# First layer of a two-layer block worked in two halves of the tokens after its attention, with squares on ScalarE and chunk states added during the linear attention

### What does this kernel compute?

```python
x = L0_attn_x                                  # (4, 1024, 128)
xn = _layernorm(x)
s = _L0_attn_ref(xn, ...)
g = _silu(_L0_ffn_ref(xn, W_fc, ln_w, ln_b, W_proj))
x = x + s * g
xn = _layernorm(x)                             # second layer
s = _L1_attn_ref(xn, wq, wk, wv, wo)           # 16 heads of 64
g = _silu(_L1_ffn_ref(xn, w_gate, w_up, w_down))   # inputs and weights through an fp4 grid
x = x + s * g

def _L0_attn_ref(x, ...):                      # W = C = 128, 16 heads of 8
    xn = _ln(x, g1, b1)
    attn_out = _swa(xn, Wqkv_a, bqkv_a, Wp_a, bp_a)    # sliding window
    ssm_out = _linattn(xn, Wqkv_s, bqkv_s, Wo_s, bo_s) # linear attention
    mixed = (attn_out + ssm_out) @ Wo + bo
    x1 = x + mixed
    h = _ln(x1, gm, bm)
    mlp = gelu(h @ W1 + b1m) @ W2 + b2m
    return x1 + mlp

def step(carry, inp):                          # linear attention, chunk by chunk
    S, z = carry
    qi, ki, vi = inp
    A = einsum('bhce,bhde->bhcd', qi, ki) * tril
    num = einsum('bhce,bhef->bhcf', qi, S) + einsum('bhcd,bhdf->bhcf', A, vi)
    den = einsum('bhce,bhe->bhc', qi, z) + A.sum(-1)
    o = num / (den[..., None] + 1e-06)
    S = S + einsum('bhce,bhcf->bhef', ki, vi)
    return ((S, z + ki.sum(2)), o)

def _L0_ffn_ref(x, W_fc, ln_w, ln_b, W_proj):  # ternary weights
    layernorm(gelu(x @ ternary(W_fc).T)) * ln_w + ln_b, then @ ternary(W_proj).T
```

### What was edited?

Behind the attention each job now covers one half of the tokens (4 tiles, 512 columns) and one PSUM bank, and its begin waits for the jobs before it on the banks it uses. The projection of the first half starts after the seventh chunk of the linear attention has been issued. The squares of the hidden layernorm are computed on ScalarE two tiles at a time in the passes n = 1 to 4, and its normalisation is split: tiles 0 to 3 on ScalarE, 4 to 7 on VectorE. The other two layernorms take their squares on ScalarE with the mean as bias and a sum as by-product, in place of VectorE's subtract, multiply and reduce. GpSimd adds one chunk state per chunk during the linear attention and copies `lin_rd` at a later point; it runs 7 fp4 steps ahead of the second layer's reciprocal roots (before: 10), and the reciprocal roots of the mlp's layernorm stand ahead of the fp4 steps (before: after three of them). ScalarE drains `x1T`, and the selection of queries stands ahead of the key projections.

```diff
@@ -68,11 +68,13 @@
     + [(f"QT{t}", "av"[t % 2], (t + 1) % 4) for t in range(4)]
     + [("xnT", "v", 1), ("v0", "v", 3), ("v1", "v", 2),
 
-     ("sumT", "a", 0), ("fT_0", "a", 1), ("mixed", "v", 2), ("fT_1", "a", 3), ("fT_2", "a", 0), ("fT_3", "a", 1),
-     ("ffn", "a", 3), ("hT", "a", 2)]
-    + [(f"w1_{f}", "a", (0, 1, 3, 2)[f]) for f in range(FB)] + [("mlp", "v", 0)]
-
-    + [("x1T", "v", 2)]
+     ("sumT0", "a", "b4"), ("mixed0", "v", "b0"), ("sumT1", "a", "b5")]
+    + [("fT_00", "a", "b1"), ("fT_10", "a", "b2"), ("mixed1", "v", "b3"), ("fT_20", "a", "b6"), ("fT_30", "a", "b7")]
+    + [(f"fT_{f}1", "a", ("b1", "b2", "b6", "b7")[f]) for f in range(FB)]
+    + [("ffn0", "a", "b4"), ("ffn1", "a", "b5"), ("hT0", "a", "b0"), ("hT1", "a", "b3")]
+    + [(f"w1_{f}0", "a", ("b1", "b2", "b6", "b7")[f]) for f in range(FB)]
...
 
-def before_on_pair(k):
-
-    return max((i for i in range(k) if JOBS[i][2] == JOBS[k][2]), default=None)
+def banks_of(k):
+
+    where = JOBS[k][2]
+    return (int(where[1]),) if isinstance(where, str) else (2 * where, 2 * where + 1)
+
+
+def before_on_banks(k):
+
+    last = {max((i for i in range(k) if n in banks_of(i)), default=None) for n in banks_of(k)}
+    return sorted(last - {None})
...
 
+            def rstd_half(k, a):
+                at = slice(4 * a, 4 * a + 4)
+                pool.wait_ge(*stat_in(0, k + 1))
+                pool.tensor_tensor(st[:, 3, at], st[:, 2, at], mhalf[:, 0:4], ALU.pow).then_inc(rstd_out.sem, 1)
+
...
@@ -578,10 +598,11 @@
                                        cst[:, C_KLE:C_KLE + P].unsqueeze(1).broadcast_to([P, GH, P]), ALU.mult)\
                         .then_inc(win_own.sem, 1)
 
-                def state_sums():
-                    pool.wait_ge(*kv_out(b, 2))
-                    pool.tensor_copy(state[:, 1, :], tmp[:, 0, :]).then_inc(state_step.sem, 1)
-                    for n in range(2, T):
+                def state_sum(n):
+                    if n == 1:
+                        pool.wait_ge(*kv_out(b, 2))
+                        pool.tensor_copy(state[:, 1, :], tmp[:, 0, :]).then_inc(state_step.sem, 1)
+                    else:
                         pool.wait_ge(*state_step(b, n - 1))
                         pool.tensor_tensor(state[:, n, :], state[:, n - 1, :], tmp[:, n - 1, :], ALU.add)\
...
@@ -601,31 +622,35 @@
                         .then_inc(lin_own.sem, 1)
 
                 for n in range(T + 1):
-                    if n == T - 1:
-                        pool.wait_ge(*den_rec(b, 1))
-                        pool.tensor_copy(lin_rd, z1[:, P:2 * P].rearrange("p (t h) -> p t h", h=H0).unsqueeze(3)
-                                         .broadcast_to([P, T, H0, E0])).then_inc(den_wide.sem, 1)
                     if n < T:
                         pad_values(n)
                     for u in range(4 * n - 3, 4 * n + 1):
                         if 0 <= u < 4 * T:
                             win_mask(u)
+                        if u == 4 * (T - 1) - 3:
+                            pool.wait_ge(*den_rec(b, 1))
+                            pool.tensor_copy(lin_rd, z1[:, P:2 * P].rearrange("p (t h) -> p t h", h=H0).unsqueeze(3)
+                                             .broadcast_to([P, T, H0, E0])).then_inc(den_wide.sem, 1)
                     if 2 <= n < T:
                         mask_queries(n - 2)
                     if n == 5:
                         pool.wait_ge(*scan_out(b, 1))
                         pool.tensor_tensor(z2[:, :], z0[:, :], qf[:, :], ALU.mult).then_inc(den_in.sem, 1)
-                    if n == 6:
-                        state_sums()
                 for n in range(5):
                     lin_values(n)
+                state_sum(1)
                 for n in range(T):
                     lin_mask(n)
+                    if n + 2 < T:
+                        state_sum(n + 2)
                     if n < 2:
                         mask_queries(n + 6)
-                    if n + 5 < T:
-                        lin_values(n + 5)
-                rstd(b, 2, hst[:, 4, :], hst[:, 3, :])
+                    if 5 <= n + 4 < T:
+                        lin_values(n + 4)
+                    if n == 5:
+                        rstd(b, 2, hst[:, 4, :], hst[:, 3, :])
+                for a in range(2):
+                    rstd_half(3 + a, a)
                 pick = [cst[:, C_PICK + k:C_PICK + k + 1] for k in range(2)]
                 fown = [0]
...
@@ -680,13 +705,10 @@
 
 
                 for n in range(FP4_STEPS):
-                    if n == 3:
-                        rstd(b, 3, st[:, 3, :], st[:, 2, :])
-                    if n == 10:
-                        rstd(b, 4, st[:, 3, :], st[:, 2, :])
-
-
-                        pool.wait_ge(*xn_ready(b, 4))
+                    if n == FP4_BEFORE:
+                        for a in range(2):
+                            rstd_half(5 + a, a)
+                        pool.wait_ge(*xn_ready(b, 6))
                         own_blocks(xnq, xn).then_inc(xnq_ready, 1)
                         pool.wait_ge(xnq_ready, 1)
...
@@ -805,51 +827,94 @@
                     act.activation(am[(4 * n + 3) % 8].rearrange("p j r -> p (j r)"), bank(3), ACT.Copy)\
                        .then_inc(lin_raw.sem, 1)
+                def hidden_squares(t):
+                    ins = act.activation(h_sq[t], hid[:, t, :], ACT.Square, bias=hst[:, 1, t:t + 1],
+                                         accum_out=hst[:, 2, t:t + 1])
+                    if t == T - 1:
+                        ins.then_inc(hid_sq.sem, 1)
+                def hidden_norm(t):
+                    act.activation(hid[:, t, :], hid[:, t, :], ACT.Identity, bias=hst[:, 0, t:t + 1],
+                                   scale=hst[:, 4, t:t + 1]).then_inc(hid_norm_a.sem, 1)
+                def drain_sumT(a):
+                    full(f"sumT{a}")
+                    act.activation(sumT[:, a * 512:(a + 1) * 512], jflat(f"sumT{a}"), ACT.Identity, bias=bsum[:, 0:1])\
+                       .then_inc(by_a.sem, 1)
                 for n in range(T):
                     lin_copy(n)
                     for t in range(2 * n, min(2 * n + 2, T)):
                         act.wait_ge(*fc_full(b, t + 1))
                         act.activation(hid[:, t, :], bank(4 + t % 2), ACT.Gelu, accum_out=hst[:, 0, t:t + 1])\
                            .then_inc(fc_gelu.sem, 1)
...
+                    if 1 <= n < 5:
+                        act.wait_ge(*hid_mean(b, n))
+                        for t in range(2 * n - 2, 2 * n):
+                            hidden_squares(t)
+                    if n == 6:
+                        act.wait_ge(*hid_shift(b, 1))
+                        hidden_norm(0)
+                    if n == 7:
+                        drain_sumT(0)
+                        for t in range(1, 4):
+                            hidden_norm(t)
+                def drain_fT(f, a):
+                    full(f"fT_{f}{a}")
+                    act.activation(hidT[:, f, a * 512:(a + 1) * 512], jflat(f"fT_{f}{a}"), ACT.Identity,
                                    bias=vec[:, V_LNB + f:V_LNB + f + 1],
                                    scale=vec[:, V_LNW + f:V_LNW + f + 1]).then_inc(by_a.sem, 1)
...
+                def ln_squares(k, src):
+                    act.wait_ge(*ln_mean(b, k + 1))
+                    for t in range(4 * (k % 2), 4 * (k % 2) + 4):
+                        ins = act.activation(tmp[:, t, :], src[:, t, :], ACT.Square, bias=st[:, 1, t:t + 1],
+                                             accum_out=st[:, 6, t:t + 1])
+                    ins.then_inc(ln_sq.sem, 1)
+                drain_sumT(1)
+                ln_squares(0, s0)
+                for f in range(FB):
+                    drain_fT(f, 0)
+                ln_squares(1, s0)
+                for f in range(FB):
+                    drain_fT(f, 1)
                 act.wait_ge(wstage_in, 16 * 6)
                 for dst, func in ((fa, ACT.Abs), (fs, ACT.Sign)):
                     for src, at in wstage:
                         ins = act.activation(dst[:, at], src, func)
                     ins.then_inc(fp4_abs, 1)
...
+                for a in range(2):
+                    full(f"ffn{a}")
+                    act.activation(gate[:, 4 * a:4 * a + 4, :], jtiles(f"ffn{a}"), ACT.Silu).then_inc(by_a.sem, 1)
+                for a in range(2):
+                    full(f"hT{a}")
+                    act.activation(xaT[:, a * 512:(a + 1) * 512], jflat(f"hT{a}"), ACT.Identity,
+                                   bias=vec[:, V_BM:V_BM + 1], scale=vec[:, V_GM:V_GM + 1]).then_inc(by_a.sem, 1)
+                for a in range(2):
+                    for f in range(FB):
+                        full(f"w1_{f}{a}")
+                        act.activation(h1T[:, f, a * 512:(a + 1) * 512], jflat(f"w1_{f}{a}"), ACT.Gelu,
+                                       bias=vec[:, V_B1M + f:V_B1M + f + 1]).then_inc(by_a.sem, 1)
```

(182 more changed lines are left out.)

104 lines of the change are left out of this document (17 added, 87 removed).

### What does the profiler show before the change?

How to read it: one execution, slowest core, us unless ns; L and a number is a source line. 1 busy time by engine, 2 the same in 40 slices (tenths; PEclk the granted TensorE clock), 3 DMA queues, 4 the chain that set the end, 5 groups by cost and what they waited for, 6 DMA issues and landing times.

```text
span 446.5 us, 7090 instructions; the slowest of 8 cores (441.2 to 446.5 us)
## 1 busy us (share of the span) xinstructions
PE 361.2 (81%) x2687; PEld 247.4 (55%) x2687; DVE 261.2 (58%) x388; ACT 223.2 (50%) x611; POOL 245.0 (55%) x181
## 2 busy tenths in 40 slices
PE   0089697778887799887762878999999899998995
PEld 0046565566665555557461445666665567565573
DVE  1625866747457237658845247557577865676343
ACT  1338376645436444653610276666567754755530
POOL 4390164556449635357975994893002995599300
PEclk9999756786568689999995899899999999999998
DMA  7600400000000000000000000000000000000000
GB/s 182 178 0 0 145 1 1 1 1 1 1 0 2 1 0 4 1 0 2 0 1 0 0 0 1 0 1 2 0 1 1 1 0 1 1 1 2 1 0 25
DMA packets 3826, 6.33 MB, mean 14 GB/s; under 512 B 528, under 2 KB 2896, under 8 KB 3536
## 3 DMA queue, kind: packets, MB, share of 16 engines
q1 hardware_dynamic: 3216, 4.67, 3.9%
q10 hardware_dynamic: 576, 1.20, 1.0%
HBM read 5.61 MB, written 0.26 MB: 13 GB/s over the span
## 4 chain that ended last, share of the span: by engine, by line
PE 64%; DVE 16%; ACT 9%; POOL 4%; issue 4%; DMA 2%; DVEq 0%; POOLq 0%; ACTq 0%
PE pair L1360 49%; PE pair L1690 7%; PE pair L1459 4%; DMA xs<-x 2%; DVE probs L1127 2%; POOL st L527 1%; ACT probs L868 1%; DVE tmp L1002 1%; PE pair L1381 1%; DVE pair L1113 1%; DVE nmx L1120 1%; ACT big L818 1%; POOL probs L577 1%; DVE nm L1252 1%; DVE sumT L1000 1%
## 5 line engine op out<-in xcount | busy, mean ns | idle before, releaser
L1252 DVE TENSOR_REDUCE nm<-pair 128x1 f32<-128x1024 f32 (+3 forms) x64 | 49.7, 817 | 26.1 <-PE pair L1360 26.0
L768 ACT ACTIVATE probs<-pair,nmx 128x128 f32<-128x128 f32 x128 | 45.2, 384 | 17.6 <-DVE nmx L1120 17.5
L675 POOL TENSOR_SCALAR fp_w<-fp_a 128x704 f32<-128x704 f32 (+2 forms) x20 | 43.2, 2159 | 1.8
L659 POOL TENSOR_TENSOR fp_a<-fp_a,qsc 128x704 f32<-128x704 f32 (+2 forms) x4 | 5.9, 1486 | 59.2 <-DVE qsc L1026 36.9
L577 POOL TENSOR_TENSOR probs<-probs,cst 128x512 f32<-128x512 f32 x17 | 21.6, 1270 | 28.3 <-ACT probs L759 24.7
L1459 PE MATMUL pair<-cst,probs 128*128 128x128 f32 x128 | 27.8, 356 | 6.4 <-DVE probs L1127 4.3
L868 ACT ACTIVATE probs<-pair,nm 128x1024 f32<-128x1024 f32 (+3 forms) x32 | 25.1, 791 | 11.2 <-DVE nm L1252 11.1
L868 ACT ACTIVATE pb<-pair,nm 128x1024 f32<-128x1024 f32 (+3 forms) x32 | 25.1, 793 | 9.6 <-DVE nm L1252 9.6
L768 ACT ACTIVATION_READ_ACCUMULATOR probs<-pair,nmx 128x1 f32 x128 | 28.6, 224 | 0.0
L1360 PE MATMUL pair<-kT_hi,qT_hi 64*128 64x512 f32 (+1 forms) x96 | 20.8, 428 | 8.0 <-ACT pb L868 3.6
L1459 PEld LDWEIGHTS pair<-cst,probs 128*128 128x128 f32 x128 | 18.1, 178 | 13.6 <-issue 13.4
(11 more groups left out here) (284 smaller groups left out, 994.4 us busy)
## 6 DMA issues: line engine op xcount, KB each, us to landing
wts<-wtab SPq DMA_DIRECT2D x1, 1216.0 KB, 13.5
hw<-head_w SPq DMA_DIRECT2D x1, 1024.0 KB, 6.5
cst<-ctab ACTq DMA_DIRECT2D x1, 523.0 KB, 13.7
xs<-x SPq DMA_DIRECT2D x1, 512.0 KB, 8.9
wv<-wv_t SPq DMA_DIRECT2D x1, 512.0 KB, 5.0
wo<-wo_t SPq DMA_DIRECT2D x2, 256.0 KB, 5.9
wts<-wtab ACTq DMA_DIRECT2D x1, 384.0 KB, 13.8
row<-rtab ACTq DMA_DIRECT2D x1, 256.0 KB, 14.0
```

Source lines behind the costliest of these rows:

```text
L675: flink(pool.tensor_scalar((fz0 if n == 3 else fz1)[:, 0:size], fa_, op, None, ALU.is_gt))
L768: ins = act.activation(pr[u % 3][:, j, :], S[:, j, P:2 * P], ACT.Exp, bias=nmx[:, u % 4, j:j + 1], accum_out=den[:, u // 4 % 2, h:h + 1])
L1252: dve.tensor_reduce(nm1[:, i % 2, h, j:j + 1], scores_of(j, h), X, ALU.max, negate=True).then_inc(s_max, 1)
```

### How long did it take before?

| what | value |
|---|---|
| median of 3 runs | 446.92 us |
| profiled execution, slowest core | 448.3 us, span 446.5 us |
| spans of the 8 cores | 441.2 to 446.5 us |
| PE / PEld busy | 361.2 / 247.4 us |
| DVE / ACT / POOL busy | 261.2 / 223.2 / 245.0 us |
| granted clock, 140 to 160 us and 230 to 246 us | 0.66 and 0.66 |
| granted clock, 160 to 230 us | 1.00 |
| PE busy, 230 to 246 us | 4.03 of 16 us |
| PE busy, 260 to 300 us | 35.14 of 40 us |

### What did the forecast say?

Behind the linear attention a serial chain, not TensorE's work, was taken to bound the kernel. The terms 7.6 + 3 + 4 + 1 - 2 = 13.6 us gave 433.3 us, predicted as 433 us, range 427 to 440.

### What happened to the run time?

Faster: a run takes 2.5% less time than it did.

The changed kernel takes 436.59 us (median of 4 runs, 436.07 to 437.87) against 447.71 us before: ratio 0.9753, 95% interval 0.9721 to 0.9784. It lies 3.6 us above the forecast of 433 us and inside its range, 427 to 440. The profiled run took 436.07 us with a span of 434.2 us.

The account below looks back on a forecast made before the run.

Parts of the forecast that it names:

- That the stage is a serial chain: Behind the linear attention: a serial chain bounds the kernel, with products taking 21.9 us of 42.1 us.
- The gaps between the products: Before the w1 products (3.2 us) and before the mlp (1.3 us): waits should shrink by about 3 us.
- ffn 4 us earlier against the end of the attention: Hidden squares and norms done earlier, and first projection under the last chunk, let ffn start some 4 us earlier.
- The tail behind the mlp: Gating, layernorm, transpose and drain before the projection: from 15.6 to about 8 us, only the second half's part exposed.
- State sums: Moving GpSimd's 3.12 us of state sums away from a crowded place gives about 1 us.
- Squares between the chunks: In the linear attention: squares between the chunks delay ScalarE's copies, costing about 1 us.
- the 1 us that had been set aside for GpSimd's steps: GpSimd ends its seven fp4 steps near when the second layer's roots are wanted, costing about 1 us.

### Why was the prediction right?

The kernel went from 447.7 to 436.6 us; 433 us had been forecast, with 427 to 440. The main cause is that in the serial stage behind the attention the work of one half of the tokens now runs under the other half's. With the same instructions in the same order, but every step made to wait for both halves of the one before, the kernel took 450.6 us, 14.0 us more and slightly more than before the change; the stretch from the last value product to the first scores of the second layer went from 50.1 back to 63.8 us (65.5 before). In that run ScalarE's order costs something of its own: its squares then hold up the drains that ffn needs, and the stretch up to ffn took 16.3 us where even the kernel before took 14.4. Another 2.4 us of it are ffn products at a granted clock of 0.50 behind the new waits (9.98 instead of 7.61 us). So 14 us is an upper bound for the overlap, and 4.5 us, what the three stages behind ffn lost without the clock's part, an estimate of the least. With one wait alone put back, VectorE beginning with the first half of the mlp only when the second was done, the stretch grew by 1.6 us.

The other parts bound it from the other side. Of the 15.4 us that the stretch lost, the early hidden norm carries 3.1 us (put back, the stretch took 53.2 us), and the squares on ScalarE and the state sums nothing that shows. The 12.3 us left belong to the halves and to what was reordered with them: the first projection under the last chunk, the query selection ahead of the keys, the drain of the transposed tokens on ScalarE. No run parts these. Nor was the kernel before held up by its ten fp4 steps of GpSimd ahead of the roots, where the changed one has seven: GpSimd had ended them and stood idle for 6.67 us when the roots were wanted at 238.32 us. They had only slowed one VectorE pass there, 2.37 in place of 1.23 us.

Term by term:

- **That the stage is a serial chain, and TensorE's work doesn't bound it.** Right. TensorE's busy time hardly moved (361.2 to 359.0 us), and the chain lost 15.4 us.
- **The gaps between the products, 3 us.** Right: from ffn to w1 and from w1 to mlp 1.5 us each.
- **ffn 4 us earlier against the end of the attention, by the early hidden norm and first projection.** Right: 4.7 us. With squares, root and norm of the hidden layernorm put back to the end of the attention and behind it the kernel took 439.8 us, and 2.6 of these 4.7 us were gone. What the first projection gave was not tried alone.
- **The tail behind the mlp from 15.6 to about 8 us.** Mechanism right, size off. It went to 10.9 us in the slowest core (4.9 us less from first mlp product to projection, where 7.6 had been forecast). Nearly all of the missing 3 us is VectorE beside GpSimd's fp4 steps: one pass took 2.42 instead of 0.69 us and an instruction on 4 elements 1.70 instead of 0.17. With four in place of seven steps ahead of the roots both ran at their short times and the stretch fell by another 3.3 us, from 18.2 to 14.9. The forecast had priced GpSimd only by when its steps would end, 1 us, and not by what they do to VectorE while they run. Yet a row it had quoted, 3.78 us for a pass over 1,024 columns that took 1.23 us elsewhere in the same trace, was that price.
- **State sums, 1 us.** Not borne out: with them put back 436.8 us. GpSimd had 3.1 us less to do there, but the mean start of the linear attention moved by 0.8 us, less than it differs between two profiled runs of kernels with the same attention (154.4 to 156.8 us), and in the run with them put back the stages behind were the same.
- **Squares between the chunks, 1 us lost.** Right: the linear attention grew from 29.0 to 29.8 us.
- **Left out: the first projection to the first scores,** 9.0 to 6.2 us. Some 1.25 us of these 2.8 are TensorE's clock: the four instructions of the first projections took 3.75 us before, at a granted clock of 0.50 from 244 to 248 us, and 1.42 + 1.08 us in the changed kernel, where the clock is back at 1.00 from 232 us, before the second pair. The rest fits the new order, in which part of the projection and of the query selection stands ahead of the second half's transpose; no run shows that alone.
- **Left out: what the second layer gives back,** 4.8 us. It had been taken as TensorE's own, so that a start 15 us earlier would end 15 us earlier. But GpSimd's chain on the fp4 weights moved up less than TensorE's scores: on average over the cores its last step began at 260.9 us against 262.6 before, the scores at 234.9 against 250.3. VectorE's tiny scale instructions, which used to fall behind that chain, now fell into it: 2.75 and 2.20 us for 32 elements per partition, 0.18 us each before, and TensorE stood still for 6.18 us behind them, 2.01 before. With seven of GpSimd's steps left out the kernel took 432.6 us and the second layer its old 192.8 us. With only the scales moved to a time when GpSimd is idle it took 434.7 us and the second layer 193.5, so the collision alone is 4.1 of the 4.8 us by that stage; ScalarE then waited 2.4 us for GpSimd's last step.

The forecast's sum was 13.6 us and the mean span fell by 10.5. The tail's 2.7 us and the 2.0 us that the two terms left out cost together, less 0.7 us more from ffn and the 1 us that had been set aside for GpSimd's steps, are 3.0 of these 3.1 us. That the forecast came so near is in part luck: of the two terms that it left out, one gave 2.8 us and the other took 4.8.

The rival was that the gain comes from taking the squares off VectorE. It fell, though one run looked like its proof. With these squares back on VectorE the kernel took 454.1 us. But in that run GpSimd's steps had slid onto VectorE's eight normalisations (8.74 instead of 2.35 us), and the granted clock was 0.81 through most of the second layer. In each of its other three executions some cores kept the high clock, and these spanned 435.1 us on average, only 2.6 us more than the changed kernel's 432.5; those at the low clock spanned 450.3. With the same squares on VectorE and GpSimd's steps held back until the normalisations are done, it took 436.7 us. So the squares can be computed on either engine in the same time, if GpSimd's steps keep off VectorE's normalisations.

The Trainium skill, "SBUF — State Buffer", section "SBUF: two separate sides", describes the port pair that VectorE and GpSimd share as an exclusive lock held for a whole instruction, where the other "fully blocks". The traces agree: the long VectorE instructions end where a GpSimd instruction ends (259.5 and 262.1 us), and with GpSimd's steps left out both are back at 0.18 us. The section limits the lock to VectorE instructions in a two-port performance mode or with two inputs in SBUF. Three kinds with one input kept their time beside GpSimd, which fits it: row maxima that read PSUM (2.35 us for two), a sum over SBUF (0.70 us at 218.81) and the reciprocal (0.36 us). That the tiny scale instructions ran in such a mode is not shown by any run.

### What carries over to other kernels?

Where whole-batch steps follow one another over several engines, cut them in two, one bank a half, before shaving any step: here it was worth at most 14 us and by estimate at least 4.5, and the moved squares nothing. Then look at what a third engine is doing at the new times: a stage that moves up by 15 us meets work that has not moved with it, first as a shared port, and behind that as a wait for its end. Take a stage's length over all cores; the slowest cores had suggested 3 us for the state sums, which are worth none, and 1.9 us for moving the scales, which gave the second layer 4.1.

### What did the runs show of the hardware that had not been expected?

- A VectorE TENSOR_SCALAR on 4 or 32 elements per partition did not end before the GpSimd instruction that was running beside it: 1.70, 2.20 and 2.75 us in place of 0.17 to 0.18. Eight short ones in a row took 8.74 instead of 2.35 us. A RECIPROCAL on the same 32 elements (0.36 us) and a TENSOR_REDUCE over 512 (0.70 us) were not held up. In proportion, a dense run of GpSimd work hurt the tiny TENSOR_SCALARs most.
- The granted clock showed a third level. In the kernel with the squares on VectorE it fell to 0.50 when TensorE stood still for 4.9 us, rose to 1.00 and went on at 0.81 from 216 us; from 280 to 360 us it averaged 0.81 on all eight cores, and all four executions of it took 452 to 454 us. The 64 products of the mlp took 8.71 us there and 7.31 in the changed kernel. The Trainium skill, "TensorE: Matmul & The Clock Gate", section "Seeing it yourself", knows such a state, 13/16 of the full clock, set for a whole die by a limit on the peak current. The level agrees. That it takes the whole die does not: in three of the four executions the low clock (0.83 to 0.85 as a core's mean, as in the profiled one) held on some cores of a die while others kept 0.89 to 0.90, for instance on cores 0 and 1 but not 2 and 3. In the profiled runs of the ten other kernels the clock from 280 to 360 us is 0.96 to 1.00 on every core, with the same products. TensorE's stop of 4.9 us is not enough to explain the level, since all cores run the same program; what set it off stays open, and no run was made on it alone.
